# Two attentions with 8-wide heads: projections once per batch, rows spread by DMA, both scores on 32-row tiles

### What is the reference?

```python
qkv = x @ w_qkv + b_qkv
q, k, v = jnp.split(qkv, 3, axis=-1)
sa = mha(q, k, v) @ w_so + b_so            # 16 heads of 8, softmax(q k^T / sqrt(8)) v
x = layer_norm(x + sa, ln_g, ln_b)
qc, kc, vc = x @ w_q + b_q, y @ w_k + b_k, y @ w_v + b_v
ca = mha(qc, kc, vc) @ w_co + b_co         # 77 keys
x = layer_norm(x + ca, ln_g, ln_b)
h = relu(relu(x @ w1 + b1) @ w2 + b2)
x = layer_norm(x + h @ w3 + b3, ln_g, ln_b)
```

### What does the change do?

- q, k and v are projected once per batch with the dense weights (128 columns, 16 heads). ACT writes the high part, DVE the whole, GpSimd the difference, and SyncE spreads them by DMA: for each head three transfers of 8 partitions for q and three for k, into double-buffered tiles whose other rows were filled once. That is 96 transfers per batch of self attention; in cross attention 48 for q, and 48 per batch for k of the context, which is projected once for all batches.
- Both scores of self attention use 32-row tiles; two heads' first scores go to two banks next to each other, and one DVE reduction takes the maxima of both.
- The output of a step is turned, multiplied by the reciprocals in place, and the output product, residual, layer norm and turn of a batch are parts of later steps (`SELF_BATCH`, `CROSS_BATCH`) in place of a drain. The last self steps and the first cross steps are braided.
- The split of the maxima moves from DVE to GpSimd. The loops are unrolled: one list `NARROW` gives every engine its order.

In the list a part is written with its lag in steps: S scores, T turned scores with exp, M/MT/QM maxima split, turned, added to q; PV product with v, OC copy, OT turn, ON normalise; QP/QE/QF/QL/QD projection of q, its parts, its spread; AT, AC, Y, U, BS, BA, RS, NM, XT, HT, KEEP output product and layer norm.

```diff
+SELF_STEP = """S0@0 T10@2 T11@2 M@1 {0}
+    S1@0 T12@2 T13@2 MT@1 QM@1 {1}
+    S2@0 T14@2 T15@2 PV2@2 {2}
+    S3@0 T0@1 T1@1 {3}
+    S4@0 T2@1 T3@1 PV3@2 OC@2 {4}
+    S5@0 T4@1 T5@1 {5}
+    S6@0 T6@1 T7@1 PV0@1 OT@2 ON@2 {6}
+    S7@0 T8@1 T9@1 PV1@1 {7}"""
+SELF_BATCH = [
+    {1: "NM0@1 NM1@1 XT@1 HT@1", 2: "KEEP@1"},
+    {3: "QP@-1 QE@-1 QF@-1", 5: "KP@-1 KE@-1 KF@-1 QL@-1", 7: "KL@-1 QD@-1 KD@-1"},
+    {0: "AT@1 AC@1", 3: "VP@-1 VE@-1", 5: "Y@1 U@1", 7: "BS0@1"},
+    {1: "BS1@1", 2: "BA@1 RS@1", 4: "NM0@1 NM1@1", 6: "XT@1 HT@1 KEEP@1"},
+]
+CROSS_STEP = """S0@0 T0@2 {0} T1@2 PV@3 OC@3 {1} S1@0 MT@1 QM@1 {2} T2@2 T3@2 OT@3 ON@3 {3} M@0"""
+CROSS_BATCH = [
+    {0: "QP@-1 QE@-1 QF@-1", 1: "BA@2 RS@2", 2: "NM0@2 NM1@2"},
+    {0: "QL@-1 QD@-1 XT@2 HT@2", 2: "KEEP@2"},
+    {},
+    {0: "AT@1 AC@1", 2: "Y@1 U@1", 3: "BS0@1 BS1@1"},
+]
...
+        def sp_place_q(sp, bb):
+            sp.wait_ge(fills_ready, 1)
...
+            sp.wait_ge(q_high, bb + 1)
+            sp.wait_ge(q_low, bb + 1)
+            for g in range(NG):
+                for j in range(NG):
+                    for r, i in enumerate((1, 2, 1)):
+                        sp.dma_start(q_st[slot_rows(j, r), bb % 2, g, :].bitcast(F32), q_dense[i][head_rows_of(g, j), :]).then_inc(q_placed[g], 16)
...
+            if kind == "S":
+                no = NO["S"][i, n]
+                if g == 0 and n == 0 and not own:
+                    pe.wait_ge(ctx_k_placed, 16 * NG * NG * DUP * (X_NO[i // NG] + 1))
+                if n == 0:
+                    pe.wait_ge(q_placed[g], 16 * NG * DUP * (i // NG + 1))
+                    if own:
+                        pe.wait_ge(k_placed[g], 16 * NG * DUP * (i // NG + 1))
...
+                wait(pe, top_ready, no - 2)
+                for u in range(2):
+                    if own:
+                        tile, h = n // 2, 2 * (n % 2) + u
+                        r = slice(h * PITCH1, (h + 1) * PITCH1)
+                        last = nc.tensor.matmul(score_pair[(no - 1) % 2][:, u, :], q_st[r, a, g, tile * P:(tile + 1) * P],
+                                                k_st[r, a, g, :], start=True, stop=True)
+                    else:
+                        tile = 2 * n + u
+                        last = nc.tensor.matmul(score_pair[(no - 1) % 2][:, u, 0:NG * SCE], q_st[:, a, g, tile * P:(tile + 1) * P],
+                                                k_cross[b][:, g, :, :].rearrange("p j k -> p (j k)"),
+                                                start=True, stop=True)
+                last.then_inc(scores_full, 1)
...
+            if kind == "T":
...
+                wait(pe, exp_ready, no - 2)
+                dst = pt_bank[(no - 1) % 2]
+                if own:
+                    c, h = n // NG, n % NG
+                    r = slice(h * PITCH1, (h + 1) * PITCH1)
+                    last = nc.tensor.matmul(dst[:, :], k_st[r, a, g, c * P:(c + 1) * P], q_max[i % 2][r, :],
+                                            start=True, stop=True)
...
-                nc.tensor.matmul(pt_bank[i % 2][0:ph.kp, :], k_turn[:, z, h, c * P:c * P + ph.kp], q_max[:, z, :],
-                                 start=True, stop=True).then_inc(ph.transposed, 1)
...
+            if kind == "S":
+                no = NO["S"][i, n]
+                dve.wait_ge(scores_full, no)
+                wait(dve, top_split, 2 * (i - 1))
+                if own:
+                    src = score_pair[(no - 1) % 2][:, :, :]
+                    at = n // 2 * NG + 2 * (n % 2)
+                    dst = nmax[:, i % 2, at:at + 2]
...
+                nc.vector.reduce_max(dst, src, AX.X, negate=True).then_inc(top_ready, 1)
...
+            if kind == "ON":
+                dve.wait_ge(misc_full, MISC_FULL["OT", i])
+                turned = proj_bank[:, :].rearrange("p (t h w) -> p t h w", t=QT, w=PITCH1)
+                inverse = rden[:, i % 2, :].rearrange("p (t h) -> p t h", t=QT)
+                nc.vector.reciprocal(inverse, turned[:, :, :, DH1]).then_inc(inverted, 1)
+                dve.wait_ge(inverted, i + 1)
...
+                nc.vector.tensor_tensor(dst, turned[:, :, :, 0:DH1], bcast(inverse.rearrange("p t (h w) -> p t h w", w=1), [P, QT, NG, DH1]),
+                                        ALU.mult).then_inc(attn_done, 1)
```

More of the change, by code:

```diff
@@ L78, in __init__ @@
             self.sums = sem(f"{name}_sums")
[L79 to L95, removed]
+        self.pt_dve = sem(f"{name}_pt_dve")
+        self.pt_act = sem(f"{name}_pt_act")
+        self.recip_done = sem(f"{name}_recip_done")
+        self.rexp_ready = sem(f"{name}_rexp_ready")
+        self.rb_ready = sem(f"{name}_rb_ready")
+        self.attn_ready = sem(f"{name}_attn_ready")
         self.staged = [sem(f"{name}_staged{i}") for i in range(2)]
@@ L102, in order_of, with tokens @@
     return [(kind, int(p[len(kind):] or 0)) for kind, p in kinds]
+def tokens(parts):
+    out = []
+    for p in parts.split():
+        head, lag = p.split("@")
+        kind = head.rstrip("0123456789")
+        out.append((kind, int(head[len(kind):] or 0), int(lag)))
+    return out
+NG = 4
+G_SELF, G_ALL = B * NG, 2 * B * NG
+SELF_STEP = """S0@0 T10@2 T11@2 M@1 {0}
[6 more added lines that the diff above has]
+    S7@0 T8@1 T9@1 PV1@1 {7}"""
@@ new lines, in narrow_step @@
+def narrow_step(step, first, count, s):
+    parts, extra = (SELF_STEP, SELF_BATCH) if first == 0 else (CROSS_STEP, CROSS_BATCH)
+    filled = parts.format(*[extra[step % NG].get(k, "") for k in range(8)])
+    out = []
+    for kind, n, lag in tokens(filled):
+        if kind in BATCH_PARTS:
+            b = step // NG - lag
+            if 0 <= b < B and not (b == 0 and lag < 0):
+                out.append((kind, first // NG + b, n))
+        elif 0 <= step - lag < count:
+            out.append((kind, first + step - lag, n))
+    return out
@@ new lines, with braid, whole @@
+READERS = {"QE", "QF", "KE", "KF", "VE", "QM", "ON", "AC", "U", "HT"}
+def braid(a, b):
+    def whole(parts):
+        atoms = []
+        for part in parts:
+            if part[0] in READERS:
+                atoms[-1].append(part)
+            else:
+                atoms.append([part])
+        return atoms
+    a, b = whole(a), whole(b)
+    out, i, j = [], 0, 0
+    while i < len(a) or j < len(b):
+        if j * len(a) < i * len(b) or i == len(a):
+            out += b[j]
+            j += 1
+        else:
+            out += a[i]
+            i += 1
+    return out
@@ new lines, in narrow_order @@
+def narrow_order():
+    own = [narrow_step(s, 0, G_SELF, s) for s in range(G_SELF + NG)]
+    cross = [narrow_step(s, G_SELF, G_SELF, s) for s in range(G_SELF + NG + 2)]
+    out = [("QP", 0, 0), ("QE", 0, 0), ("QF", 0, 0), ("KP", 0, 0), ("KE", 0, 0), ("KF", 0, 0), ("QL", 0, 0), ("QD", 0, 0),
+           ("KL", 0, 0), ("KD", 0, 0), ("VP", 0, 0), ("VE", 0, 0), ("XF", B + 1, 0), ("XD", B + 1, 0)]
+    for s in range(G_SELF):
+        out += [("XF", B, 0), ("XD", B, 0)] if s == G_SELF - 2 else []
+        out += own[s]
+        if s == G_SELF - 3:
+            out += [("QP", B, 0), ("QE", B, 0), ("QF", B, 0), ("QL", B, 0), ("QD", B, 0)]
+    out += braid(own[G_SELF], cross[0])
+    out += braid(own[G_SELF + 1], cross[1])
+    out += braid(own[G_SELF + 2], cross[2] + cross[3])
+    out += [("XF", B + 2, 0), ("XD", B + 2, 0)]
+    out += braid(own[G_SELF + 3], cross[4] + cross[5])
+    out += cross[6] + [("XD", B + 3, 0)]
+    for s in range(7, G_SELF + NG + 2):
+        out += cross[s]
+    return out
@@ L105, in wait, with ordinals @@
+NARROW = narrow_order()
+def ordinals(kind):
+    keys = [(i, n) for k, i, n in NARROW if k == kind]
+    assert len(set(keys)) == len(keys)
+    return {key: no + 1 for no, key in enumerate(keys)}
+NO = {kind: ordinals(kind) for kind in {k for k, _, _ in NARROW}}
+MISC = [(k, i) for k, i, _ in NARROW if k in ("QP", "KP", "VP", "MT", "OT", "AT", "Y", "XT")]
+MISC_FULL = {key: no + 1 for no, key in enumerate(MISC)}
+NARROW_FIRST = 14
 def wait(eng, sem, count):
@@ L138, in build @@
         bank = lambda name: ctx.enter_context(nc.psum_tensor(name, [P, 512], F32))
-        score_bank = [bank(f"score_bank{i}") for i in range(4)]
+        score_bank_pair = [ctx.enter_context(nc.psum_tensor(f"score_pair{i}", [P, 2, 512], F32)) for i in range(2)]
+        score_bank = [score_bank_pair[i // 2][:, i % 2, :] for i in range(4)]
         pt_bank = [bank(f"pt_bank{i}") for i in range(2)]
@@ L170, in build @@
         wo_sb = sb("wo_sb", [P, 8, D])
[L171 to L178, removed]
+        w_own = sb("w_own", [P, 3 * D])
+        w_xq = sb("w_xq", [P, D])
+        w_xk = sb("w_xk", [DC, D])
+        w_xv = sb("w_xv", [DC, D])
+        w_out = sb("w_out", [P, 2, D])
         biases = sb("biases", [P, 4, D])
@@ L336, in stage_weights @@
                 ws = [t["L0_xattn_" + n][:, bass.ts(p, P)] for n in ("wq1", "wk1", "wv1")]
-            elif ph.name == "cross0":
+            else:
```

(210 more changed lines are left out.)

566 lines of the change are left out of this document (246 added, 320 removed), and 4 rows, old and new, of the table att.

### What did one profiled run look like?

One profiled execution on the slowest core, in us unless ns is written; L12 is line 12 of the kernel. 1 busy time (PEld: TensorE's weight loads), 2 busy tenths in 40 slices (PEclk: granted clock), 3 DMA queues, 4 the chain that ended last, 5 costly groups with the idle time before them and its releaser, 6 DMA issues.

```text
span 1481.8 us, 23809 instructions
## 1 busy us (share of the span) xinstructions
PE 1345.2 (91%) x7284; PEld 840.8 (57%) x7284; DVE 880.5 (59%) x1748; ACT 802.1 (54%) x1675; POOL 329.9 (22%) x296
## 2 busy tenths in 40 slices
PE   3889899899899998999998979999999987998897
PEld 1556556556565577666667544444444455666454
DVE  4677777777777744666663343666666653666111
ACT  2677777777777731444440324666666544773221
POOL 3000000000000021111122331333333344444211
PEclk8999999999999997999999975999999997999899
DMA  3100100100001401222210000000000002220000
GB/s 85 38 26 25 37 25 25 37 25 31 31 25 37 36 10 64 75 76 76 82 57 4 4 27 15 24 25 25 25 25 25 9 17 85 67 65 1 0 15 15
DMA packets 101226, 51.69 MB, mean 35 GB/s; under 512 B 49056, under 2 KB 87968, under 8 KB 101185
## 3 DMA queue, kind: packets, MB, share of 16 engines
q1 hardware_dynamic: 99920, 47.50, 11.2%
q0 software_dynamic: 1264, 3.66, 0.8%
HBM read 17.64 MB, written 1.05 MB: 13 GB/s over the span
## 4 chain that ended last, share of the span: by engine, by line
PE 78%; issue 9%; DVE 6%; ACT 2%; POOL 2%; SPq 1%; DMA 1%; DVEq 0%; POOLq 0%; ACTq 0%
PE score_bank L682 12%; PE out_bank L707 10%; PE score_bank L808 8%; PE pt_bank L693 8%; PE pt_bank L829 7%; PE score_bank L923 6%; PE out_bank L841 5%; PE proj_bank L760 3%; PE proj_bank L656 2%; PE score_bank L648 2%; PE proj_bank L661 2%; PE proj_bank L648 2%; DVE q_lo L1244 2%; PE pt_bank L817 1%; ACT q_lo L1058 1%
## 5 line engine op out<-in xcount | busy, mean ns | idle before, releaser
L1336 DVE TENSOR_REDUCE nmax<-score_bank 128x1 f32<-128x512 f32 (+1 forms) x320 | 196.6, 645 | 129.1 <-PE score_bank L808 127.4
L1183 ACT ACTIVATE arena<-pt_bank 128x512 f32<-128x512 f32 (+1 forms) x320 | 182.6, 596 | 116.9 <-PE pt_bank L829 112.7
L1272 DVE TENSOR_REDUCE nmax<-score_bank 128x1 f32<-128x512 f32 (+1 forms) x320 | 202.0, 640 | 64.5 <-PE score_bank L682 61.2
L510 POOL TENSOR_TENSOR rexp<-rden,ones 128x512 f32<-128x512 f32 x64 | 67.9, 1061 | 645.9 <-DVE rden L1286 490.8
L693 PE MATMUL pt_bank<-ident,arena 128*128 128x128 f32 (+1 forms) x1280 | 189.7, 275 | 0.6 <-ACT pt_sb L1107 0.6
L693 PEld LDWEIGHTS pt_bank<-ident,arena 128*128 128x128 f32 (+1 forms) x1280 | 155.0, 142 | 57.4 <-issue 33.0
L1095 ACT ACTIVATE arena<-score_bank,nmax 128x512 f32<-128x512 f32 x256 | 174.8, 685 | 5.1 <-DVE nmax L1272 3.5
L707 PE MATMUL out_bank<-pt_sb,v_sb 128*64 128x512 f32 (+1 forms) x640 | 152.1, 603 | 1.0 <-DVE arena L1302 1.0
L829 PE MATMUL pt_bank<-q_lo,k_turn 128*128 128x512 f32 (+1 forms) x320 | 145.4, 487 | 1.8 <-ACT arena L1183 0.9
L1107 ACT COPY pt_sb<-pt_bank 128x512 f32<-128x512 f32 (+1 forms) x160 | 93.6, 585 | 94.7 <-PE pt_bank L693 94.6
L1293 DVE COPY pt_sb<-pt_bank 128x512 f32<-128x512 f32 (+1 forms) x160 | 109.1, 682 | 55.4 <-PE pt_bank L693 55.3
(11 more groups left out here) (161 smaller groups left out, 2144.5 us busy)
## 6 DMA issues: line engine op xcount, KB each, us to landing
h_st<-hT SPq DMA_DIRECT2D x96, 256.0 KB, 2.3
wq_st<-in_L_xattn_wq SPq DMA_DIRECT2D x64, 64.0 KB, 1.9
wk_st<-in_L_xattn_wk SPq DMA_DIRECT2D x32, 64.0 KB, 1.9
wv_st<-in_L_xattn_wv SPq DMA_DIRECT2D x32, 64.0 KB, 2.0
wk_st<-in_L_xattn_wk SPq DMA_DIRECT2D x32, 48.0 KB, 1.9
wv_st<-in_L_xattn_wv SPq DMA_DIRECT2D x32, 48.0 KB, 1.9
c_st<-ctxT SPq DMA_DIRECT2D x48, 29.2 KB, 2.0
x<-in_x SPq DMA_DIRECT2D x4, 256.0 KB, 3.9
```

The lines of the kernel that those rows point to most:

```text
L1183: nc.scalar.activation(exps[0:ph.kp, c, h, :], pt_bank[n % 2][0:ph.kp, :], ACT.Exp).then_inc(ph.exp_done, 1)
L1272: nc.vector.reduce_max(nmax[:, a, n * u:(n + 1) * u], src, AX.X, negate=True).then_inc(ph.rowmax, 1)
L1336: nc.vector.reduce_max(nmax[:, a, n * u:(n + 1) * u], src, AX.X, negate=True).then_inc(ph.rowmax, 1)
```

### How long did it take before?

| | us |
|---|---|
| median of 3 runs | 1484.4 |
| lowest, highest | 1477.95, 1488.17 |
| the profiled execution, its time | 1483.5 |
| the profiled execution, its span | 1481.8 |

### Did it help?

The kernel now needs 6.2% more time.

The changed kernel takes 1573.6 us (median of 4 runs, 1570.3 to 1583.3) beside 1484.7 us for the kernel before: ratio 1.0615, 95% interval 1.0551 to 1.0679. It is slower by 6%, where 1415 us was forecast.

A forecast was written before the change was run, and what follows sets the result against it. TensorE was taken to bound self attention, DMA issues to pace the cross part. Self scores end near 1144 instead of 1190, cross part near 1323 instead of 1390: 67 us off 1481.8 gives 1415 us, range 1365 to 1460.

The forecast's parts named there:

- What bounds, and the step's price: Self attention: TensorE bounds it, busy 308.8 of 312.7 us; a step falls from 19.5 to 14.5 us, 232 us for 16.
- the savings that the forecast named: TensorE per self step: scores 8 us for some 13, projections save about 2, reciprocals' transposes 0.6, batch work adds 0.5.
- The price of an issue: SyncE's spread of q and k, 96 issues per batch on one queue: estimated 0.5 us an issue.
- The first scores wait for 60 issues: Start of self attention: 60 issues take 30 us, so first scores start near 899 instead of 877.
- In each later batch: Self attention after the first batch: each later batch loses about 3 us to the spread.
- In the cross part: Cross attention: five groups of 48 issues, 24 us each, pace it: 14 + 120 + 45 us, ending near 1323 instead of 1390.
- the last batch with its drain: End of cross attention: 45 us after the five groups of issues.
- The lower clock: TensorE: slower early clock costs 4 us; in the adverse case, waiting for placed rows brings the lower clock for long stretches.
- The named way to the other side: Both attentions: issues cost 0.64 us, clock lower; self steps near 19 us, cross part 190, end near 1510; chance of slower 0.08.

### Why was the prediction wrong?

**The main cause.** The spread of q and k by DMA sets the pace of both narrow-head attentions. SyncE issues 768 small transfers there, one every 0.67 us, and the scores wait for them. Shown: with a third of the issues and the same bytes the kernel took 1367.8 us instead of 1573.6; with all the issues and, for q and the self attention's k, an eighth of the bytes it took 1571.2 (a single run).

**What bounds, and the step's price: right in the main.** TensorE was the limit before, and 14.5 us were forecast for a self step that took 19.5. With a third of the issues, where the rows mostly come in time, a step takes 14.4 us between two spreads of q and 13.8 over all 16. TensorE's matmuls did overlap on their 32-row tiles; in a fed stretch of 18 us TensorE is busy for 16.4 and DVE for 15.5. Some luck is in it: the savings that the forecast named leave 12.4 us (19.5 less 5, 2 and 0.6, plus 0.5) and not its "13 to 15", and 14.5 was a choice within them. The order of the steps and the batch work in them cost nothing that shows.

**The price of an issue: wrong, the step that failed.** The prediction put 0.5 us between two measured prices, 0.34 us (8 partitions, from DRAM) and 0.60 us (128 partitions, from SBUF), as if the number of partitions made the difference. In the main the source's memory does: with k's transfers read from DRAM, 48 of them took 16.2 us, and the 48 of q in the same run, 8 partitions of the same length from SBUF, 32 to 34 us. The kernel before had it at one line: 0.38 us from DRAM and 0.60 from SBUF, both with 128 partitions. Why a source in SBUF costs more, no run here shows. One issue every 0.67 us is a third more than forecast, and a batch's 96 then take 64 us, longer than its four steps (55 us). It acts in three places:
- The first scores wait for 60 issues, 40 us for 30. They start 46.7 us after the first batch's projections start, where 36 were forecast: 11 us more.
- In each later batch the spread can start only behind the second step of the batch before, and the first step waits for 60 issues and a landing: 42 to 43 us from the spread's start to the first scores (983.34 to 1025.32, 1049.33 to 1092.35, 1122.45 to 1164.47), where 32 were forecast. Three times, 31 us more.
- In the cross part five groups of issues stand end to end, 162 us (1280.41 to 1442.69) for 120: 42 us more.

That is 84 of the 160 us by which the forecast missed.

**An order that was left out.** The context's k for the second batch, 48 issues, stands in the queue between the first batch's k and the second batch's q (951.09 to 983.07), though it is needed far later. The last part of the second batch's q, GpSimd's, was ready at 947.1, so this alone adds 32 us between the first scores of the first two batches: they lie 97 us apart, those of the next ones 67 and 72, and 61 were forecast for each. The forecast had no term for it. In the same way the context's k for the first batch is issued at the start of the cross part: its first scores stand until 1265.6, and the next projection of q is ordered behind them, so the queue is idle from 1264.5 to 1280.4. From the last self scores to the next group that is 53 us, where 14 were forecast. Other terms came out shorter: the third and fourth batch's spreads start 24 and 30 us behind the first scores of the batch before, where 29 were forecast, and the last batch with its drain 35 us for 45. Together the self scores took 299 us where 245 were forecast, and cross attention with its drain 250 where 179 were.

**The lower clock.** It was granted behind the waits (0.77 in the self scores, 0.68 in the cross part), but the steps themselves stayed near their price: the first two batches' four steps of first scores took 55 and 54 us (928.5 to 983.5, 1025.3 to 1079.3). In self attention the time went into the waits.

**Ahead of the attentions: wrong.** The prediction let this part alone. The attentions start at 881.8 instead of 863.1. Of the 18.7 us, 11.9 are DVE's normalisation standing behind GpSimd's new fills (13.07 us for 1.21). With the fills started later it took 1.21 us again, the first spread started 8.6 us earlier, and the kernel took 1560.4 us, with an interval that overlaps that of the changed kernel. The rest, some 6.5 us, arises at the start of the feed-forward part, which now also projects the context; how it divides was not tried. By the Trainium skill, page "SBUF — State Buffer", section "SBUF: two separate sides", DVE's two-port operations and GpSimd share a port pair that is locked for a whole instruction, and the one that comes second blocks. The trace agrees in that two of DVE's operations ended within 0.1 us of the ends of the two fills. Which came first it doesn't bear out: the held operation has its start 2 us ahead of the first fill's (574.7 and 576.9), though starts on GpSimd are rough.

**The sum.** Start 18.7, first scores 11, self scores 54, cross part 71, and the feed-forward tail 6: 160 us over the forecast 1415, which is the 1575.1 us span of the profiled execution.

**The named way to the other side** (issues of 0.64 us and a lower clock behind the waits) had the cause right. Its self steps near 19 us came out, at 18.7; its cross part of 190 us took 250, so its 1510 us was too little, and its chance was 0.08.

### What carries over to other kernels?

Price a plan of many small DMAs by the issue: count the transfers, multiply by the measured issue time of the same kind (same source memory), and compare it with the work that is to hide it; bytes are no guide here, 16 KB and 2 KB cost the same. Then put the issues in the order in which they are needed, and count the spread's latency in every batch whose spread can start only a few steps ahead. Here q's 48 issues went out before any of k's, so the first step waited for 60 issues though it reads only 12 of q's and 12 of k's. By an estimate from 0.67 us an issue, alternating q and k by head group would let a batch's first scores start 24 us earlier; but a step would then need 24 issues, 16 us, beside 13.8 us of work, so the queue would still set the pace. No run tried it.

### What did the runs show of the hardware?

- SyncE's issue of a DMA took 0.62 us (48 in 32.0) with an SBUF source and 0.30 us (48 in 16.2) with a DRAM source, 8 partitions of 2 KB in both; from SBUF it was the same for 2 KB rows, 256-byte rows and the context's 308-byte rows, and 0.71 us with 24 partitions. By the Trainium skill, page "DMA: Bandwidth & Descriptors", section "Rules for kernel authors", spreading DMAs over SyncE, ScalarE and GpSimd brings no bandwidth and saves only the sequencer's issue time; no run here shows it. SyncE's durations of single issues, min/median/max in ns, in the run with k read from DRAM and in the changed kernel:

```profile
L591 SPq DMA_DIRECT2D arena<-in_L_xattn_w x192: 279/295/443, 919.7 to 1152.1; - x192
```

```profile
L590 SPq DMA_DIRECT2D k_turn<-dense x192: 624/624/635, 919.0 to 1186.4; - x192
```

- Matmuls on different 32-row tiles run beside each other: two first scores of two heads and two turned scores of the other two start together, and all four take 0.50 us at full clock, what one took alone among 128-row ones. TensorE's timeline with a third of the issues:

```profile
955.21 0.49 PE L971 MATMUL score_pair<-k_turn,split 32*128 32x512 f32 x2
955.21 0.50 PE L996 MATMUL pt_bank<-q_top,k_turn 32*128 32x512 f32 x2
```

- A reduction over two banks, 128x1024 elements, took 1.22 us, where one over one bank took 0.69 us.
